# Gathers that run at most three groups ahead of their use, instead of six

**Trace summary.** One profiled execution on the slowest core, in us unless ns is written; L12 is line 12 of the kernel. 1 busy time (PEld: TensorE's weight loads), 2 busy tenths in 40 slices (PEclk: granted clock), 3 DMA queues, 4 the chain that ended last, 5 costly groups with the idle time before them and its releaser, 6 DMA issues.

```text
span 13010.9 us, 121410 instructions
## 1 busy us (share of the span) xinstructions
PE 6977.3 (54%) x35139; PEld 6063.3 (47%) x35139; DVE 5379.1 (41%) x12172; ACT 3043.9 (23%) x7299; POOL 9420.9 (72%) x9933
## 2 busy tenths in 40 slices
PE   8430000333333688888889998984444444333333
PEld 2230000333333677777778888873333333333333
DVE  6991000333333566666656666662222222222121
ACT  0000000000000455555555555551111111000000
POOL 5777776777777677777767777757777776777777
PEclk5555555555555555555555555555555555555555
DMA  1000001111111222222232222232222223111112
GB/s 36 5 15 10 5 5 39 27 27 27 27 27 28 43 48 52 52 52 49 48 60 63 60 62 63 63 54 45 50 49 49 50 50 48 27 27 27 27 27 26
DMA packets 430147, 505.99 MB, mean 39 GB/s; under 512 B 235856, under 2 KB 245584, under 8 KB 417584
## 3 DMA queue, kind: packets, MB, share of 16 engines
q0 software_dynamic: 317504, 279.59, 14.9%
q1 hardware_dynamic: 97730, 214.09, 4.9%
q10 hardware_dynamic: 14316, 4.81, 0.2%
HBM read 397.49 MB, written 94.54 MB: 38 GB/s over the span
## 4 chain that ended last, share of the span: by engine, by line
POOL 58%; issue 21%; DMA 8%; PE 7%; DVE 5%; ACT 1%; DVEq 0%; SPq 0%; POOLq 0%
POOL Z L653 50%; POOL bins_dst L629 8%; DMA Z<-table,pd 5%; PE ps L1517 2%; DMA Z<-table_a,pd 2%; DVE pd L1070 1%; PE ps L1487 1%; PE ps L1442 1%; PE ps L1444 1%; PE ps L1550 1%; PE ps L1443 1%; DVE ps L1065 0%; DMA Z<-table_b,pd 0%; DVE Z L1176 0%; DVE ps L1137 0%
## 5 line engine op out<-in xcount | busy, mean ns | idle before, releaser
L653 POOL DMA_INDIRECT Z<-table,pd x4986 | 4704.7, 944 | 1854.0 <-issue 1488.1
L1532 PE MATMUL ps<-Z 128*128 128x65 f32 x9972 | 2318.4, 420 | 3741.8 <-DVE Z L1176 1331.8
L1532 PEld LDWEIGHTS ps<-Z 128*128 128x128 f32 x9972 | 2187.1, 329 | 4003.8 <-issue 3915.4
L629 POOL DMA_INDIRECT bins_dst<-slot_d x1612 | 1576.8, 978 | 587.2 <-issue 489.1
L653 POOL DMA_INDIRECT Z<-table_a,pd x1662 | 1568.0, 943 | 580.6 <-issue 538.4
L653 POOL DMA_INDIRECT Z<-table_b,pd x1662 | 1568.1, 944 | 556.2 <-issue 510.1
L1115 DVE TENSOR_TENSOR Z<-ps,pd 128x768 f32<-128x768 f32 x831 | 794.8, 957 | 2837.8 <-PE ps L1532 2829.8
L697 ACT COPY ps<-zeros 128x390 f32<-128x390 f32 x1385 | 670.8, 485 | 4120.9 <-DVE pay_d L1326 2945.4
L1487 PE MATMUL ps<-pay_d,Z 128*128 x6648 | 1533.1, 421 | 24.4 <-ACT Z L712 24.4
L1517 PE MATMUL ps<-Z 128*128 128x65 f32 x6648 | 1518.3, 415 | 31.4 <-issue 24.3
L1517 PEld LDWEIGHTS ps<-Z 128*128 128x128 f32 x6648 | 1480.4, 332 | 64.2 <-issue 49.5
(11 more groups left out here) (237 smaller groups left out, 7920.1 us busy)
## 6 DMA issues: line engine op xcount, KB each, us to landing
pay_d<-locals_ SPq DMA_DIRECT2D x92, 1152.0 KB, 6.7
Z<-table,pd POOLq DMA_INDIRECT x4986, 2.5
table_b<-pay_d SPq DMA_DIRECT2D x192, 256.0 KB, 2.4
Z<-table_a,pd POOLq DMA_INDIRECT x1662, 2.5
Z<-table_b,pd POOLq DMA_INDIRECT x1662, 2.5
bins_dst<-slot_d POOLq DMA_INDIRECT x1612, 2.1
table_a<-kept SPq DMA_DIRECT2D x94, 256.0 KB
slot_d<-pay_d SPq DMA_DIRECT2D x62, 91.0 KB, 1.9
```

The costliest lines, as they stand in the source:

```text
L629: nc.gpsimd.indirect_dma_start(bins_dst, bass.IndirectOffsetOnAxis(ap=slot_d[0:LANES, s, c, FIELDS:FIELDS + 1], axis=0), slot_d[0:LANES, s ...
L653: nc.gpsimd.indirect_dma_start(rows[:, at.slot, j, 0:width], None, ps_.table, bass.IndirectOffsetOnAxis(ap=pdi[:, g * ITEMS + j, ps_.colum ...
L1532: last = mm(p_pair[:, at.three, bass.ds(offset_of(at, j), ROW)], hot_d[:, at.three, j, :], given, start=False, stop=j == ITEMS - 1, skip_g ...
```

**Old kernel.**

- time, median of 3 runs: 13007.35 us (13005.2 to 13010.65)
- profiled execution's own time: 13012.73 us
- its span: 13010.9 us
- Pool busy: 9420.9 us (72%)
- TensorE matmul busy: 6977.3 us (54%)
- VectorE busy: 5379.1 us (41%)
- ScalarE busy: 3043.9 us (23%)
- chain that ended last, by engine: POOL 58%, issue 21%, DMA 8%, PE 7%, DVE 5%
- Pool's gathers (L653), all passes: 8,310 of 943 to 944 ns mean
- idle before them, "issue": 2536.6 us in 8,024 times
- idle before them, a gather's own transfer: 267.6 us in 139 times (first three passes)
- idle before them, VectorE's message: 32.4 us in 58 times

**Computes.**

```python
h = relu(layernorm(x)); x = x + segment_sum(norm[:, None] * h[src], dst)      # layer 0: softmax weights of the edges
h = relu(layernorm(x))                                                      # layer 1: twice
for beta in L1_gnn_beta:
    nh  = h / max(|h|, EPS)
    e   = beta * sum(nh[src] * nh[dst], -1)
    ee  = exp(e - segment_max(e, dst)[dst])
    p   = ee / segment_sum(ee, dst)[dst]
    h   = relu(segment_sum(h[src] * p[:, None], dst))
x = x + h
h = relu(layernorm(x)); x = x + segment_sum(h[src] @ W16[type16], dst)      # layer 2
h = relu(layernorm(x)); x = x + segment_sum(h[src] @ W32[type32], dst) / in_degree + h @ W_self + bias   # layer 3
```

**Modification.** A constant `LEAD` = 3 takes the place of `RING` = 6 in one wait of Pool. Pool starts the gathers of group g when the message (or, in the plain passes, the sum) of group g-3 is done, instead of that of group g-6. The ring of `rows` keeps its six slots, and nothing else changes; the clearing of the PSUM tiles by ScalarE is in both kernels.

```diff
@@ -14,6 +14,7 @@
 RING = 6
 LONG = 12
 THREE = 3
+LEAD = 3
 CREDIT = 16
@@ -644,7 +645,7 @@
                 width = ROW if ps_.softmax else D
                 for g in range(NG):
                     at, ago = At(g), At(g - 1) if g else None
-                    pool.wait_ge(used, done(g + (ps_.gather if ps_.scaled else ps_.every) - RING))
+                    pool.wait_ge(used, done(g + (ps_.gather if ps_.scaled else ps_.every) - LEAD))
                     for j in range(ITEMS):
                         if j == THREE - 1 and ago:
                             pool.wait_ge(gathered[ago.slot], (ps_.gathers(ago) + 1) * (16 * THREE))
```

**Outcome.** Run time went up by 1.2%.

The kernel with the lead of three took 13156.2 us (13146.65 to 13170.42, 6 runs), against 13006.28 us for the kernel before on the same chip. The ratio is 1.0117, 95% interval 1.0104 to 1.013: slower by 150 us.

What follows compares the result with a forecast made beforehand. The prediction took Pool to bound the kernel in all five edge passes. It summed the softmax losses as 46 x 4.2 = 193 us over 13,010 us and forecast 13,190 us, with a range of 13,050 to 13,380 us.

Steps and rivals of the forecast that it cites:

- Pool bounds the kernel, so a wait for a message is paid in full: All five edge passes: six gathers take Pool 7.49 us, idle nearly only in issue gaps, so any message wait costs fully.
- An undisturbed turn loses nothing: Softmax passes: message ends 0.62 us before Pool's next group, less an estimated 0.3 us for the signal: just no loss.
- A block costs up to 2.1 us in the second softmax pass, and about 1.2 us net per six groups in the first: Softmax turns finishing a block: Pool starts some 2.1 us later; loss per six groups about 1.2 us first pass, 3 us second.
- The block's matrix products delay the following turns as well: Second softmax pass: a finished block's products also delay PE's part of following turns, so about 3 us lost per six groups.
- Nothing in the edge pass, since the group waited for is over two groups old: Edge pass: rows are freed by work on group g-3, some 10 us of slack, so no loss expected.
- Nothing in the plain passes: Two plain passes: rows are freed by work on group g-3, some 10 us of slack, so no loss expected.

**Why the direction was right, and which terms were off.**

The main cause: in the two softmax passes the message that now frees Pool's next group comes at the very end of VectorE's turn, only about 0.6 us before Pool wants it in an undisturbed turn. Once per finished block, 48 times a pass, ScalarE loads the exponential's function table again, 1.28 us, just before the message, and Pool, which bounds the kernel, waits. The two passes grew from 4469.4 to 4599.2 us, by 129.8 us. With the table loads taken out of both kernels the same short lead cost these passes 35.3 us, so 94.5 us, 73% of the loss there, needs the table loads. By the medians of the whole kernels it is 79 us, some 60%; single profiled executions do not tell it more closely. The other 22 us are the start of the edge pass.

- "Pool bounds the kernel, so a wait for a message is paid in full": mostly right. In the second softmax pass 92 us of added net waiting gave 90 us of length. In the first, 21.5 us hid in waits for gather transfers, as had been allowed for.
- "An undisturbed turn loses nothing": right. With the lead of three and the wait moved behind the first gather of each group, 1.25 us later, the loss of the two passes fell from 130 to 41 us, and with a lead of four each pass came within 4 us of before. If every turn had been late, the number of message waits would be near 277 a pass; it was 77 and 100, and 26 of the 100 were of 0.3 us, which is the plain issue gap. The 0.3 us estimated for the signal to reach Pool was 0.27 us: that long after the end of the message Pool starts in the kernel after.
- "A block costs up to 2.1 us in the second softmax pass, and about 1.2 us net per six groups in the first": the mechanism was right and both sizes were too large. The first pass lost 39.7 us where 55 us (46 x 1.2) were expected, the second 90.1 us where 138 us (46 x 3) were. The late turn from which the 2.1 us were read, at 7626 us of the kernel before, was not a usual one: in it a gather had landed late as well (Pool's third gather starts at 7626.65 us, with the product at 7626.48). Of the 90 late turns with a table load in the kernel after (Pool waits over 0.6 us for their message), only 18 are of that kind, with a wait of 2.37 us (2.07 us beyond the issue gap); the others have a median of 1.35 us in the first pass and 1.76 us in the second. The trace also has 48 such turns a pass and not 46.
- "The block's matrix products delay the following turns as well": this step failed. It was the reason for the dearer second pass, and was put at 1.6 us per block, 72 us, before it was tried. With two thirds of that TensorE work left out, the pass was no shorter (2320.0 against 2312.7 us), though Pool's waits for messages in it fell from 125.9 to 107.1 us: a small part in the lateness is possible. The median wait of the turns with a table load alone is 1.36 us there, instead of 1.76. In the timeline a turn with matrix products ends its message 5.91 us behind the start of VectorE's product (6831.42 to 6837.33 us) instead of 5.69 us, and 0.2 us is inside the slack. That the second pass would lose more than the first came true, but not for the reason given.
- "Nothing in the edge pass, since the group waited for is over two groups old": this step failed too. It was true of the steady part, and the start was forgotten. VectorE enters the pass some 60 us after Pool, and a shorter lead means less gathered by then: Pool waited 37.1 instead of 15.0 us. With the short lead in that pass alone the kernel lost 22 us.
- "Nothing in the plain passes": right, -1.4 and -3.6 us.

So the sum held 193 us for the softmax passes and nothing else. On 13,007 us that gives 13,200 us; the 13,190 us that were forecast are 10 us below the sum, without a reason. What came was 63 us less in the softmax passes and 22 us more at the start of the edge pass, 150 us in all. The two errors partly cancel, and in that the nearness of the forecast is luck.

What made the second pass dearer than the first was read from the trace and not tried by itself. The block's turn there often follows a gather that landed late: in 17 of the 46 late turns with a table load, against 1 of 44 in the first pass. Pool's third gather and VectorE's product are then released by the same landing. In an undisturbed turn that gather starts some 1.3 us after the product; here it starts with it, so Pool wants the next group that much sooner, and the wait is 2.37 us instead of some 1.35 us. In 43 of the 46 turns VectorE's product was held up by a gather's landing, and in none by TensorE. Without table loads this leaves waits of 1.09 us, and 30.9 of the remaining 35.3 us are in that pass. Why gathers land late is open. Of the 1386 gathers of the two softmax passes whose landing the trace of the kernel before shows, the 107 that were under way during one of 46 broadcast loads of node indices (1152 KB each) took a median of 3.4 us to land, the others 2.5 us, so these loads are one suspect. To test this they would have to be made smaller at both leads; that was not done.

**What to carry to other kernels.**

A limit on how far a producer runs ahead is free only if the event it waits for comes early in the consumer's turn. Compare the producer's next start with the end of that event in the longest turn, not in the usual one; here one group more (a lead of four) was enough for all turns but three. Look at the entry of each pass by itself too: when the consumer starts late, the lead is what the producer gets done meanwhile, and a group less is a group's time lost.

**What was not expected.**

- With the lead of six, taking the square roots' table loads out of the softmax passes made the kernel 44 us faster (0.9966, interval 0.9954 to 0.9979), although Pool hardly ever waited for a message there (3.3 us in the first pass before, 2.7 us without the loads). In the profiled execution, the fastest of that kernel's six, the first pass gained 34.9 us, of which 30.7 us were waits for gather transfers. How table loads on ScalarE come to matter for the landing of gathers was left open.
- Two causes of lateness (1.28 us of table load, and a gather that landed late) make a wait of 2.37 us when they fall into the same turn. Apart, each still costs: in the first softmax pass of the kernel after the late turns with a table load alone have a median wait of 1.35 us, and 16 with a late landing alone have 1.02 us, each with the issue gap of 0.30 us in it. Of the 20 longest waits in the second pass of the kernel after, 17 were 2.36 to 2.39 us.
